# An MoE kernel's expert sum kept in one DRAM tensor that begins as x2, with gb applied per slot

## What was changed

There is one sum, acc_d, written with x2 by the mixer. h2_d's rows become 512 + 32 + 512 values wide; the mixer fills the last 512 of each row with gb of its batch entry, and the gathers bring them along. VectorE multiplies yo by them, in place, before the rows are added. Gathered tiles are now six, not four, and a gather waits for yo of the slot that had the tile before. Rows of a slot are added when the slot two before has landed and, if the slot begins a new expert (a table holds that), also the slot just before. The output is four DMAs from acc_d to out, DRAM to DRAM.

```diff
-TOK = HID + EXP
+TOK = HID + EXP + HID
+SEEN = 6
...
# the mixer: x2g = x2 * (1/gb) on GpSimd is gone
-                        sp.wait_ge(s_x2g, c)
-                        sp.dma_start(acc_d[0][(c - 1) * P:c * P, :], x2g[:, :]).then_inc(s_sx, 16)
+                        sp.wait_ge(s_x2b, c)
+                        sp.dma_start(acc_d[(c - 1) * P:c * P, :], x2[:, :]).then_inc(s_sx, 16)
...
+                    if n > 0 and s == 6 and n // STEPS < BATCH:
+                        b = n // STEPS
+                        sp.dma_start(h2_d[b * SEQ:(b + 1) * SEQ, HID + EXP:],
+                                     mod_d[b:b + 1, 5 * HID:6 * HID].broadcast_to([SEQ, HID])).then_inc(s_gb, 16)
...
# routing: no zero fill of a second sum; six small VectorE steps build tab_w (which slots begin an expert)
+                    link(nc.vector.tensor_tensor(fresh[:, 1:], bank[3][0:1, 1:COLS], eid[:, 0:COLS - 1], ALU.not_equal))
...
# GpSimd
-                    def add_rows(s):
+                    def add_rows(s, fresh):
                         if s >= 2:
                             pool.wait_ge(scattered[s % 2], 16 * (s // 2))
                             pool.sem_inc(may_write, 1)
-                        pool.wait_ge(y_read, s + 1)
-                        pool.indirect_dma_start(acc_d[s % 2], rows(s), yo[s % 4][:, :], None,
+                        if s >= 3:
+                            pool.wait_ge(scattered[(s - 1) % 2], fresh + 16 * ((s - 1) // 2))
+                        elif s >= 1:
+                            pool.wait_ge(scattered[(s - 1) % 2], 16 * ((s - 1) // 2 + 1))
+                        pool.sem_inc(may_add, 1)
+                        pool.wait_ge(yo_made, s + 1)
+                        pool.indirect_dma_start(acc_d, rows(s), yo[s % 4][:, :], None,
                                                 compute_op=ALU.add).then_inc(scattered[s % 2], 16)
...
-                        for i in range(UNROLL * g, UNROLL * (g + 1)):
-                            pool.wait_ge(w_set, i + 1)
-                            pool.wait_ge(x_turned, i + 1)
+                        word = pool.value_load(tab_w[0:1, g:g + 1], min_val=0, max_val=2 ** 20 - 1)
+                        for u in range(UNROLL):
+                            i = UNROLL * g + u
+                            if i >= LAG:
+                                pool.wait_ge(w_set, i - LAG + 1)
+                                pool.wait_ge(x_turned, i - LAG + 1)
+                                pool.wait_ge(yo_made, i - LAG + 1)
                             gather(i + 4)
                             if i >= LAG:
-                                add_rows(i - LAG)
+                                add_rows(i - LAG, (word >> (5 * u)) & 16)
...
# VectorE, after yo is formed
+                                dve.wait_ge(y_read, s + 1)
+                                dve.wait_ge(gathered[s % SEEN], 16 * (s // SEEN + 1))
+                                nc.vector.tensor_tensor(yo[s % 4][:, :], yo[s % 4][:, :], xg[s % SEEN][:, HID + EXP:],
+                                                        ALU.mult).then_inc(yo_made, 1)
...
# the end: reading both sums, adding, multiplying by gb and storing are gone; instead
+                    for k in range(2):
+                        sp.wait_ge(scattered[k], most)
                     for b in range(BATCH):
-                        sp.dma_start(gb[:, b, :], mod_d[b:b + 1, 5 * HID:6 * HID].broadcast_to([P, HID])).then_inc(c_gb, 16)
+                        sp.dma_start(out[b], acc_d[b * SEQ:(b + 1) * SEQ, :]).then_inc(c_out, 16)
+                    sp.wait_ge(c_out, 16 * BATCH)
```

More of the change, by code:

```diff
@@ L224, in mixer @@
         x2 = sb("x2", [P, HID])
-        rg_b = sb("rg_b", [P, HID])
-        x2g = sb("x2g", [P, HID])
         h2 = sb("h2", [P, HID])
@@ L278, in mixer @@
         s_rows = sem("s_rows")
+        s_gb = sem("s_gb")
         s_modT = sem("s_modT")
@@ L318, in mixer @@
         s_x2b = sem("s_x2b")
-        s_x2g = sem("s_x2g")
         s_sx = sem("s_sx")
@@ L369, in mod_load @@
                 def mod_load(b):
-                    for j, dst in ((2, ga_b), (4, cb_b), (3, sb_b), (6, rg_b)):
+                    for j, dst in ((2, ga_b), (4, cb_b), (3, sb_b)):
                         sp.dma_start(dst[:, :], mod_d[b:b + 1, j * HID:(j + 1) * HID].broadcast_to([P, HID])) \
@@ L426, in _ @@
                             sp.dma_start(mod_d[:, j * HID:(j + 1) * HID], tile[rows, :]).then_inc(s_rows, 16)
-                        sp.dma_start(mod_d[:, 6 * HID:], x2[mod_at[5][0], :]).then_inc(s_rows, 16)
                     if n == 5:
-                        sp.wait_ge(s_rows, 80)
+                        sp.wait_ge(s_rows, 64)
                         mod_load(0)
                         residual(0)
+                    if n > 0 and s == 6 and n // STEPS < BATCH:
+                        b = n // STEPS
+                        sp.dma_start(h2_d[b * SEQ:(b + 1) * SEQ, HID + EXP:],
+                                     mod_d[b:b + 1, 5 * HID:6 * HID].broadcast_to([SEQ, HID])).then_inc(s_gb, 16)
                     if s == 1 and 0 <= u + 2 < UNITS:
@@ L460, in _ @@
                                 mod_load(c // NQ)
+                sp.wait_ge(s_gb, 16 * BATCH)
                 sp.wait_ge(s_sx, 16 * CHUNKS)
@@ L873, in norm2 @@
                     nc.gpsimd.tensor_tensor(rs2[:, :], rs2[:, :], mhalf[:, 0:1], ALU.pow).then_inc(s_rs2, 1)
[L874 to L878, removed]
                     pool.wait_ge(s_xn2, c + 1)
-                    pool.wait_ge(s_bc, 64 * (c // NQ + 1))
+                    pool.wait_ge(s_bc, 48 * (c // NQ + 1))
                     link(nc.gpsimd.tensor_tensor(h2[:, :], h2[:, :], cb_b[:, :], ALU.mult))
@@ L951, in mod_row @@
                                                               op1=ALU.mult)
-                        link(last)
                         if j == 5:
-                            nc.vector.reciprocal(sgn, row).then_inc(s_row, 1)
+                            last.then_inc(s_row, 1)
+                        else:
+                            link(last)
                 def stats(u, q):
@@ L1163, in residual_sum @@
                     dve.wait_ge(s_rms, c + 1)
-                    dve.wait_ge(s_bc, 64 * (c // NQ + 1))
+                    dve.wait_ge(s_bc, 48 * (c // NQ + 1))
                     if c:
@@ L1222, in build @@
     x, cT, wmod, w_in, w_out, convp, vecs, mup, nw, dcol, gwT, wexp, bexp = ins
-    mod_d = nc.dram_tensor("mod_d", [BATCH, 7 * HID], F32, kind="Internal").ap()
+    mod_d = nc.dram_tensor("mod_d", [BATCH, 6 * HID], F32, kind="Internal").ap()
     cum_d = nc.dram_tensor("cum_d", [UNITS, HEADS, 3, UT], BF16, kind="Internal").ap()
     h2_d = nc.dram_tensor("h2_d", [(NT + 1) * P, TOK], F32, kind="Internal").ap()
-    acc_d = [nc.dram_tensor(f"acc_d{i}", [(NT + 1) * P, HID], F32, kind="Internal").ap() for i in range(2)]
+    acc_d = nc.dram_tensor("acc_d", [(NT + 1) * P, HID], F32, kind="Internal").ap()
     with ExitStack() as whole:
@@ L1242, in build, with experts @@
               mod_d, cum_d, acc_d, h2_d, bank, ident, upto, ones, tv, ti)
-        experts(nc, wexp, bexp, mod_d, h2_d, acc_d, out, bank, ident, upto, ones, tv, ti)
-def experts(nc, wexp, bexp, mod_d, h2_d, acc_d, out, bank, ident, upto, ones, tv, ti):
+        experts(nc, wexp, bexp, h2_d, acc_d, out, bank, ident, upto, ones, tv, ti)
+def experts(nc, wexp, bexp, h2_d, acc_d, out, bank, ident, upto, ones, tv, ti):
     TK = NT * TOPK
@@ L1260, in experts @@
         tab_s = sb("tab_s", [1, 1], I32)
+        tab_w = sb("tab_w", [1, GROUPS], I32)
         wr = sb("wr", [P, RAW, WEXP])
@@ L1310, in experts @@
             old = tb("old", [1, GROUPS], I32)
+            fresh = tb("fresh", [1, COLS])
             ev = tb("ev", [P, TK])
@@ L1371, in _ @@
                     sp.wait_ge(r_zero, 1)
[L1372 to L1375, removed]
+                    sp.dma_start(acc_d[NT * P:, :], zero[:, 0:HID]).then_inc(zeroed, 16)
                     sp.dma_start(h2_d[NT * P:, :], zero[:, :]).then_inc(zeroed, 16)
                     sp.wait_ge(r_sum, TOPK)
-                    sp.dma_start(h2_d[0:NT * P, HID:TOK].rearrange("(t p) e -> p t e", p=P),
+                    sp.dma_start(h2_d[0:NT * P, HID:HID + EXP].rearrange("(t p) e -> p t e", p=P),
                                  tok_w[:, :, :]).then_inc(r_tokw, 16)
@@ L1382, in _ @@
                     sp.wait_ge(r_tokw, 16)
-                    sp.wait_ge(zeroed, 48)
+                    sp.wait_ge(zeroed, 32)
                 @block.scalar
@@ L1502, in _ @@
                                                             in1=of_group(eid, first), op0=ALU.mult, op1=ALU.add))
+                    link(nc.vector.memset(fresh[:, 0:1], 0.0))
+                    link(nc.vector.tensor_tensor(fresh[:, 1:], bank[3][0:1, 1:COLS], eid[:, 0:COLS - 1], ALU.not_equal))
+                    link(nc.vector.scalar_tensor_tensor(out=packed[:, :], in0=of_group(fresh, 1), scalar=float(EXP),
```

(39 more changed lines are left out.)

## The program it belongs to

```python
mod = (silu(c) @ wmod).reshape(4, 6, 1, 512)              # sa, ca, ga, sb, cb, gb
gb = sign(gb) * maximum(abs(gb), 0.25)                    # one row of 512 per batch entry, 4 entries
h  = layernorm(x) * (1 + ca) + sa
x2 = x + ga * mamba_mixer(h)                              # 4 x 512 tokens x 512
h  = layernorm(x2) * (1 + cb) + sb
# 32 experts, top 4 per token: y = sum over 4 of weight * expert(h)
#   expert: act = clip(up) + 1 times min(gate,7) * sigmoid(1.702 * gate);  act @ w_down + b_down
out = x2 + gb * y
```

## The kernel as it stood

| | |
|---|---|
| three runs, median | 1370.62 us |
| the profiled execution, its own time | 1368.04 us |
| its span | 1366.3 us |
| PE busy, 850 to 1250 us | 99.8 to 100% of each 100 us, granted clock 1.00 |
| DMA engines' busy share, 850-950, 950-1050, 1050-1150, 1150-1250, 1250-1331 us | 0.81, 0.89, 0.90, 0.65, 0.51 |
| bytes moved in the same stretches | 242, 278, 277, 144, 91 GB/s |
| expert weight loads issued after 860 us | 24, one per expert left in the ring's wake |
| gather, issue to landing (80 of them) | 4.1 / 4.6 / 11.9 us (min / median / max) |
| adding DMA, issue to landing (82) | 4.6 / 5.3 / 11.1 us |
| PE's waits for a gather after 860 us | 0.2 us in total |
| last adding DMA starts | 1322.57 us |
| sums read back from | 1331.28 us to the end of the span |

### Profiler output for the unedited kernel

How to read it: one execution, slowest core, us unless ns; L and a number is a source line. 1 busy time by engine, 2 the same in 40 slices (tenths; PEclk the granted TensorE clock), 3 DMA queues, 4 the chain that set the end, 5 groups by cost and what they waited for, 6 DMA issues and landing times. The chain is left out here.

```text
span 1366.3 us, 21082 instructions
## 1 busy us (share of the span) xinstructions
PE 1182.3 (87%) x6583; PEld 715.7 (52%) x6583; DVE 869.8 (64%) x1629; ACT 618.4 (45%) x1329; POOL 466.0 (34%) x424
## 2 busy tenths in 40 slices
PE   5869998989989899999897447999999999999960
PEld 3636665666656656666554234445444444444430
DVE  3768778698687986978866483444444444444435
ACT  1566766757668576685665122222222222222210
POOL 4120341333323323142243222444444444444430
PEclk8979999999999999999997657999999999999985
DMA  6623322342224322342210267968897998755549
GB/s 210 223 67 102 80 86 70 106 117 63 80 76 122 90 69 86 87 111 64 79 42 33 85 238 295 325 143 242 258 354 218 314 292 235 182 96 95 91 80 368
DMA packets 101380, 204.12 MB, mean 149 GB/s; under 512 B 17517, under 2 KB 56703, under 8 KB 96275
## 3 DMA queue, kind: packets, MB, share of 16 engines
q1 hardware_dynamic: 77240, 148.07, 32.3%
q0 software_dynamic: 18848, 46.02, 16.0%
q10 hardware_dynamic: 5179, 8.61, 1.7%
HBM read 162.50 MB, written 40.17 MB: 148 GB/s over the span
## 5 line engine op out<-in xcount | busy, mean ns | idle before, releaser
L1664 PE MATMUL bank<-wr,xT 128*128 x672 | 303.0, 594 | 0.2 <-issue 0.2
L526 PE MATMUL bank<-hT,wring 128*128 128x256 f32 x1152 | 279.4, 394 | 8.3 <-ACT cv L706 5.7
L526 PEld LDWEIGHTS bank<-hT,wring 128*128 128x128 f32 x1152 | 219.6, 197 | 47.6 <-issue 11.1
L1622 POOL DMA_INDIRECT acc_d<-yo,idx x82 | 130.2, 1588 | 242.1 <-DVE yo L1753 242.1
L1664 PEld LDWEIGHTS bank<-wr,xT 128*128 128x128 f32 x672 | 127.8, 191 | 160.3 <-issue 160.3
L1731 DVE TENSOR_TENSOR gu<-bank,br 128x512 f32<-128x512 f32 x84 | 58.1, 692 | 219.8 <-PE bank L1664 219.8
L759 ACT ACTIVATE M<-bank 128x512 f32<-128x512 f32 x256 | 139.1, 600 | 102.3 <-PE bank L486 102.2
L1713 ACT ACTIVATE at<-bank 128x256 f32<-128x256 f32 x83 | 31.9, 384 | 338.3 <-PE bank L1671 338.3
L1183 DVE TENSOR_TENSOR M<-M,cbm 128x1024 f32<-128x1024 f32 x128 | 167.3, 1307 | 26.0 <-ACT M L764 24.8
L1680 PE MATMUL bank<-wr,at 128*128 x328 | 154.3, 593 | 0.0
L764 ACT ACTIVATE M<-M 128x512 f32<-128x512 f32 x256 | 148.3, 640 | 0.0
(11 more groups left out here) (244 smaller groups left out, 1647.0 us busy)
## 6 DMA issues: line engine op xcount, KB each, us to landing
wr<-in_wexp SPq DMA_DIRECT2D x32, 1536.0 KB, 9.3
wring<-in_w_in SPq DMA_DIRECT2D x72, 512.0 KB, 4.3
br<-in_bexp SPq DMA_DIRECT2D x32, 512.0 KB, 11.0
acc_d<-zero SPq DMA_DIRECT2D x1, 4352.0 KB, 13.6
x_in<-in_x SPq DMA_DIRECT2D x8, 512.0 KB, 4.0
x<-in_x SPq DMA_DIRECT2D x16, 256.0 KB, 3.1
acc_d<-x2g SPq DMA_DIRECT2D x16, 256.0 KB, 4.6
h_d<-h SPq DMA_DIRECT2D x16, 256.0 KB, 2.7
```

What stands on the lines that cost most here:

```text
L526: last = nc.tensor.matmul(t[:, side * UT:(side + 1) * UT], w[:, k, side * P:(side + 1) * P], hT[:, k, :], start=(k == 0), stop=(k == KH - 1))
L1622: pool.indirect_dma_start(acc_d[s % 2], rows(s), yo[s % 4][:, :], None, compute_op=ALU.add).then_inc(scattered[s % 2], 16)
L1664: product = nc.tensor.matmul(GUB[c][:, :], xT[c][:, k * P:(k + 1) * P], part(wr, rings[u + LAG], k * 2 * FF, 2 * FF), start=(k == 0), stop ...
```

## Expected

PE was taken to bound the kernel, never idle from 850 us to the last slot, 5.81 us a slot. 1371 + 2 (start) + 30 (stalls) - 18 (end) = 1385 us; predicted 1383 us, range 1351 to 1425.

## On the chip

Run time went up by 4.9%.

The kernel after takes 1437.34 us (median of 4 runs, 1434.62 to 1438.74) against 1370.82 us: ratio 1.0488, 95% interval 1.0463 to 1.0513. It is 67 us slower; 1383 us with a range to 1425 had been forecast. The profiled execution took 1438.74 us, the slowest of the four; its span is 1437.0 us.

What follows compares the result with a forecast made beforehand.

Steps and rivals of the forecast that it cites:

- The end gets 15 to 22 us shorter: End of the kernel: one 4.2 MB copy replaces 12.6 MB, taking 12 to 20 us; 15 to 22 us gained.
- The start: Start of the kernel: wider gathers and the table were to cost some 2 us.
- Extra VectorE work and removed GpSimd work are off the path: Slots and mixer: VectorE's extra multiply, some 0.7 us, fits its idle time; the mixer's removed GpSimd work was off the path.
- From the yo that a gather waits for to its own transpose there are 7.3 us, and under a load it needs more to land: Gathers in the slots: slack falls from 11.9 to 7.3 us; under a weight load a gather had taken 10.5 us.
- way to the other side: Slots: gather queued before its slot's adding DMA lands within 7.3 us under load, no stalls, 1353 us; faster had chance 0.34.
- Two thirds of 24 loads stall PE by 2 us or so, 25 to 40 us: Slots beginning an expert: about two thirds of 24 weight loads stall PE by 2 us or so, 25 to 40 us.
- Rows twice as long: undisturbed about 5 us, costs nothing: Gathers in the slots: with rows twice as long, an undisturbed gather lands in about 5 us and costs nothing.

## Review

### Why the direction was right and the size wrong

The forecast was 1371 us, plus 2 at the start, plus 30 of PE stalls under expert weight loads, less 18 at the end. Slower was given the larger chance, and it came out slower, but 1437 us. The change puts two new waits on GpSimd's instruction stream. The **landing wait**: if a slot begins a new expert, its rows are added only when the slot just before has landed. The **tile wait**: a gather waits for yo of the slot six earlier, which had its tile. Kernels without the one, the other or both were run, with the change's wide rows and with the narrow ones of before. Where the landing wait is away, the slots go to two sums of which one is read; where the tile wait is away, there are eight gathered tiles; where rows are narrow, gb is left out.

The medians, by which of the change's waits are there, and by the rows' width (one sum or two, six gathered tiles or eight; the end of the kernel is the short one in all):

| | rows of 1056 values | rows of 544 values |
|---|---|---|
| landing wait and tile wait | 1437.3 us (the kernel after) | 1397.9 us |
| tile wait alone | 1413.8 us | 1371.6 us |
| landing wait alone | 1413.7 us | 1388.4 us |
| neither | 1362.3 us | not run |

The slots of each profiled execution, from the first gate and up matmul to the start of the last adding DMA, with what PE waited for gathers and GpSimd for landings of adding DMAs (up to 1.8 us of such waits just before a gather is left out in the two rows with the landing wait alone and in that with neither):

| kernel | slots' stretch | PE on gathers | GpSimd on landings |
|---|---|---|---|
| before | 487.3 us | 0.2 us | 0.3 us |
| after | 577.9 us | 60.9 us, 20 times | 147.3 us |
| tile wait alone, wide | 556.4 us | 45.1 us, 21 times | 2.7 us |
| landing wait alone, wide | 555.5 us | 50.0 us, 17 times | 178.8 us |
| neither, wide | 504.8 us | 14.2 us, 9 times | 3.6 us |
| both, narrow | 546.0 us | 38.6 us, 20 times | 114.1 us |
| tile wait alone, narrow | 517.1 us | 19.0 us, 25 times | none |
| landing wait alone, narrow | 533.3 us | 31.7 us, 14 times | 148.7 us |

**The main cause.** The change makes gathers late while expert weights are being loaded, by the two waits on GpSimd's one instruction stream. With both waits taken away and everything else of the change kept (wide rows, gb per slot, the short end), the kernel took 1362.3 us in place of 1437.3: the two waits together are 75 us. That is 8 us less than the kernel before takes, in a kernel that leaves out half of the sum. Either of them alone, beside the wide rows, costs 51 us (1413.8 and 1413.7 against 1362.3). They overlap. The likely reason is that a gather goes out when the later of the two has been met, and that both are late in the same bursts; no run isolates this.

**"The end gets 15 to 22 us shorter": right.** From the last adding DMA's start to the end of the span it is 20.8 us against 43.7, 22.9 us less, just beyond the forecast. The start, which was to cost 2 us, came 3.0 us later, but no trace resolves so little: in the other kernels with wide rows the first gate and up matmul starts between 831.4 and 833.6 us, earlier than the 835.3 of before. These two terms are not where the error is.

**"Extra VectorE work and removed GpSimd work are off the path": right for the multiply, not tested for GpSimd's mixer work.** With neither wait, PE runs at the granted clock 1.00 from 850 to 1250 us with the extra multiply in place; the slots' stretch exceeds that of before by 17.5 us, 14.2 of it gather waits. With the tile wait the multiply isn't free of effect: the gather waits for its result.

**"From the yo that a gather waits for to its own transpose there are 7.3 us, and under a load it needs more to land": right, and a little too generous.** The gather starts about 0.8 us after that yo is done, so that from its issue 6.5 us are left (1275.35 to 1281.86 us in the kernel after, where nothing stalls). In the same kernel gathers issued at 994.85 and 1000.66 us, beside loads at 993.43 and 999.24 us, landed after 10.0 us in the median, and up to 13.2 us was seen. The forecast's way to the other side, that a gather put ahead of its slot's adding DMA lands in time even under a load, is refuted by this: the first of these two was so placed, and PE idled 2.41 us for it. Behind the last load the wide gathers land in 4.3 us and PE never waits for one. On this the Trainium skill, "DMA: Bandwidth & Descriptors", section "Issuing engines are not separate DMA queues", says that DMAs started by different engines all run on the same 16 DMA engines and interleave there. The trace agrees: adding DMAs from GpSimd's queue take 5.2 us with no weight load about and 12.3 and 9.5 us beside SyncE's loads, with the DMA engines' share at 0.98 from 994 to 1009 us and 1.03 from 1009 to 1022 us.

**"Two thirds of 24 loads stall PE by 2 us or so, 25 to 40 us": the step that failed.** The sum took 30 us for it; the slots' stretch grew by 90.6. With the measured terms the sum reads 1371 + 3 + 91 - 23 = 1442 us, and the medians differ by 4 us less than the two profiled executions. The count was about right, 20 waits against 16. Three things were sized too small.

- A stall is 3.0 us in the mean (60.9 us over 20) and up to 6.3, not 2: 31 us more than the 30.
- The clock was left out of the sum. After some of these idle times the granted clock falls for a while: it is 0.94 in the mean from 850 to 1250 us against 1.00. The 328 down matmuls took 171.2 us against 154.3, 16.9 us more; 672 gate and up matmuls at 6 ns more each add some 4 us, and the transposes 4.3 us (53.6 us against 49.3). These 25 us come on top of the waits, and the forecast had nothing for them; together they are 86 of the 90.6 us by which the slots' stretch grew. What the last 4 or 5 us are stays open. The longer matmuls go with the waits: with wide rows and the tile wait alone the down matmuls took 166.2 us, with the landing wait alone 165.0, with neither 154.6. The Trainium skill, "TensorE: Matmul & The Clock Gate", section "What's actually happening", has the two levels and says that they follow how busy the array has lately been. The trace agrees in its direction: 0.50 was granted from 1022 to 1028 us, after an idle time of 5.05 us, and 1.00 where PE had no gaps.
- Loads were priced one at a time. The trace of before shows them in bursts where experts have one slot each (967.63, 973.44, 979.24, 986.23 us), and there the landing wait makes a chain. In the kernel after the chain that ended last reads, start and us:

```profile
996.13 12.29 DMA acc_d<-yo,idx
1009.23 9.46 DMA acc_d<-yo,idx
1019.49 7.16 DMA acc_d<-yo,idx
1027.45 4.75 DMA acc_d<-yo,idx
```

  Adding DMAs then cannot follow each other faster than they land, while PE wants one per 5.81 us. With this wait alone and narrow rows, where the gathers have their old tile slack back, the kernel still took 1388.4 us and PE waited 31.7 us for gathers.

**"Rows twice as long: undisturbed about 5 us, costs nothing": true only undisturbed.** Without the two waits the wide rows leave the kernel 14.2 us of gather waits; with them they cost 39 us (1437.3 against 1397.9), with the tile wait alone 42 us, with the landing wait alone 25 us. The forecast gave the width no term of its own in the stalls. The mean share of the DMA engines from 950 to 1150 us is lower after (0.85, 0.86) than before (0.89, 0.90), but only since the slots ran slower: with the wide rows and neither wait it is 0.94 and 0.99, and within bursts it is about 1 in both kernels. So landings are long in a burst where the DMA engines are full, before as after, and the wide rows add to what is moved; no run separates their being full from the loads as such. Before, the slack of 11.9 us covered the long landings; the two waits took it away.

Open: the runs with two sums read back only one of them, so they price the waits and not a kernel with two sums. The corner with narrow rows and neither wait was not run. By the spans' parts it would lie near 1350 us (1370 + 3 - 23), which is an estimate.

### What to carry to other kernels

A wait added to an engine off the critical path is priced by the slack of what stands behind it on that engine, and that slack must be held against the worst landing time under the kernel's own bursts of loads, not the median: here 4.3 us undisturbed and 9 to 13 us in a burst, against 6.5 us left. Two such waits on one stream do not add: taking one away gave 24 us, both 75 us, so try them together before calling either harmless. Where an ordering rule makes each DMA wait for the last one's landing, compare landing time with the pace of the loop: once it is longer, the chain can set the pace, and deeper buffers may not help for long. The run with eight tiles and narrow rows (1388.4 us) speaks for this, but no run shows it alone. A mean busy share of the DMA engines says little about this: a slower kernel shows a lower one, though its bursts are as full.

### What the runs showed of the hardware

- Doubling the gathered row's values cost little where no load ran: behind the last load a gather took 4.3 us to land with 1056 values (27 gathers, the kernel after) and 3.4 us with 544 (19 gathers from 1262 to 1370 us, both waits kept). Over all the slots, loads included, with both waits in place, it was 5.5 us against 4.0 us in the median with 544 values.
- Short idle times of PE cost a good deal beyond themselves: 61 us of waits brought some 25 us of longer matmuls. With the tile wait alone and narrow rows, 25 short waits of at most 2.1 us left the down matmuls at 597 ns, nearly the 593 of before; the kernel after, with waits to 6.3 us, has 648 ns. The length of a wait alone doesn't tell which it will be: in the kernel after the granted clock was 0.53 from 1045 to 1048 us, behind a wait of 2.09 us, and 1.00 from 1183 to 1188 us, behind one of 3.30 us.
- Adding DMAs land in 5.2 us with no load about; in a burst, with the DMA engines' share at 0.98 to 1.03, three in a row took 12.3, 9.5 and 7.2 us.
- Four copies from DRAM to DRAM, 4.2 MB in all, landed 9.8 us after their issue in the median, and the kernel ended 15.5 us after the first was issued (1421.45 to 1437.0 us).
